# Which chunks of an adjacency matrix are loaded in halves, in a graph attention layer on 8 cores

## The diff under test

In the kernel before, chunks 0 to 20 come whole and chunks 21 to 31 in halves. After the change, the seven chunks of a list come in halves and all others whole. The count that ACT waits for on the semaphore of second halves follows the list. The order of the chunks, the parts of the masks and the host's layout rule (by `PIECES_AT`) stay.

```diff
-SPLIT_FROM = 21
-PIECES_AT = {n: (0, CW) if n < SPLIT_FROM else (0, PW, CW) for n in range(NCH)}
+SPLIT = (10, 11, 17, 18, 22, 26, 28)
+PIECES_AT = {n: (0, PW, CW) if n in SPLIT else (0, CW) for n in range(NCH)}
...
         def raw_there(n, piece):
 
             if piece:
-                return raw_rest_in[n % RAW], 16 * sum(m % RAW == n % RAW for m in range(SPLIT_FROM, n + 1))
+                return raw_rest_in[n % RAW], 16 * sum(m % RAW == n % RAW and m <= n for m in SPLIT)
             return raw_in[n % RAW], 16 * (n // RAW + (n % RAW > 0))
```

## The computation

```python
# x: 8192 x 256 f32, adj: 8192 x 8192 int32 of 0 and 1
H = X @ W_fc + b_fc
s_src = H @ w_att[:d]
s_dst = H @ w_att[d:]
scores = s_src[:, None] + s_dst[None, :] + b_att
scores = jnp.where(A > 0, scores, NEG_INF)
alpha = jax.nn.softmax(scores, axis=1)
return alpha @ H
...
x = _layernorm(x + gnn(x, adj, W_fc, b_fc, w_att, b_att), axis=-1)
```

## Baseline

| What | Value |
|---|---|
| Time, median of 3 runs | 154.78 us (154.75 to 155.33) |
| The profiled execution's own time | 155.79 us |
| Its span, slowest core (core 6) | 154.0 us |
| Spans of the 8 cores | 152.2 to 154.0 us |
| Granted TensorE clock, mean of a core | 0.990 to 0.999 |
| PE busy | 136.6 us (89%) |
| ACT busy | 116.0 us (75%) |
| DVE busy | 115.9 us (75%) |
| Bytes moved by DMA | 43.50 MB, mean 283 GB/s |
| DMA busy, between 5 and 127 us | 9 tenths or more in every slice |
| Loads of chunks | 21 of 1024 KB, 22 of 512 KB |
| From issue to landing, median | 17.4 us and 16.5 us |

### Its profile

How to read it: one execution, slowest core, us unless ns; L and a number is a source line. 1 busy time by engine, 2 the same in 40 slices (tenths; PEclk the granted TensorE clock), 3 DMA queues, 4 the chain that set the end, 5 groups by cost and what they waited for, 6 DMA issues and landing times.

```text
span 154.0 us, 3328 instructions; the slowest of 8 cores (152.2 to 154.0 us)
## 1 busy us (share of the span) xinstructions
PE 136.6 (89%) x1191; PEld 116.8 (76%) x1191; DVE 115.9 (75%) x400; ACT 116.0 (75%) x186; POOL 27.3 (18%) x53
## 2 busy tenths in 40 slices
PE   7968839957999878999999999999999999999950
PEld 7857628746888667888888788888886877899830
DVE  1379496697639399889897989895967759758791
ACT  3244669587999784989979689999886899864540
POOL 4300300500070000071000050025000700005260
PEclk9999999999999999999999999999999999999995
DMA  5999999999999999999999999999999997000024
GB/s 158 234 313 304 343 346 321 335 330 349 332 330 326 333 361 330 347 332 318 344 341 334 342 326 318 352 330 334 320 345 333 326 343 252 34 0 0 26 121 139
DMA packets 9235, 43.50 MB, mean 283 GB/s; under 512 B 1024, under 2 KB 1280, under 8 KB 6528
## 3 DMA queue, kind: packets, MB, share of 16 engines
q1 hardware_dynamic: 9216, 43.26, 84.5%
HBM read 42.21 MB, written 1.05 MB: 281 GB/s over the span
## 4 chain that ended last, share of the span: by engine, by line
DMA 67%; PE 12%; ACT 7%; DVE 6%; issue 3%; POOL 1%; SPq 1%; ACTq 0%; POOLq 0%
DMA raw<-in_adjT 67%; PE banks L876 7%; ACT mask L508 6%; DVE G L638 2%; PE banks L293 2%; PE banks L299 2%; ACT G L488 2%; PE banks L266 1%; DVE mask L725 1%; POOL e L454 1%; DVE xsum L665 1%; DVE y L309 1%; DVE stats L314 1%; POOL rstd L327 0%; SPq L400 0%
## 5 line engine op out<-in xcount | busy, mean ns | idle before, releaser
L876 PE MATMUL banks<-G,mask 128*128 128x257 f16 x1024 | 117.8, 273 | 9.5 <-ACT mask L508 5.6
L876 PEld LDWEIGHTS banks<-G,mask 128*128 128x128 f16 x1024 | 98.2, 97 | 26.4 <-issue 9.6
L508 ACT ACTIVATE mask<-raw,step_bias 128x1024 f16<-128x1024 int32 (+1 forms) x71 | 70.2, 1033 | 15.7 <-DMA raw<-in_adjT 15.4
L454 POOL TENSOR_TENSOR e<-euler,above 128x4 f32<-128x4 f32 (+1 forms) x15 | 18.2, 1225 | 99.0 <-DVE above L623 99.0
L638 DVE SCALAR_TENSOR_TENSOR G<-x_all,e,G 128x256 f16<-128x256 f32 x64 | 26.9, 481 | 8.3 <-ACT G L488 8.3
L488 ACT ACTIVATE G<-x_all,e 128x256 f16<-128x256 f32 x64 | 27.2, 496 | 3.2 <-POOL e L454 2.6
L596 DVE CUSTOM_DVE_ANT_0 junk_dve<-x_all,wd 128x256 bf16<-128x256 f32 x60 | 21.6, 420 | 0.6 <-DMA x_all<-in_x_nodes 0.4
L646 DVE TENSOR_SCALAR banks<-banks,e 128x257 f32<-128x257 f32 x28 | 11.7, 486 | 8.7 <-PE banks L876 4.9
L665 DVE TENSOR_TENSOR xsum<-xsum,x_all 128x1024 f32<-128x1024 f32 x14 | 17.1, 1220 | 0.0
L498 ACT ACTIVATE banks<-banks,e 128x257 f32<-128x257 f32 x28 | 10.6, 435 | 0.1
L327 POOL TENSOR_TENSOR rstd<-mv,mhalf 128x1 f32<-128x1 f32 x8 | 4.5, 566 | 21.3 <-DVE mv L318 21.2
(11 more groups left out here) (85 smaller groups left out, 73.1 us busy)
## 6 DMA issues: line engine op xcount, KB each, us to landing
raw<-in_adjT SPq DMA_DIRECT2D x21, 1024.0 KB, 17.4
raw<-in_adjT SPq DMA_DIRECT2D x22, 512.0 KB, 16.5
x_all<-in_x_nodes SPq DMA_DIRECT2D x16, 512.0 KB, 17.0
out<-y SPq DMA_DIRECT2D x1, 512.0 KB, 3.6
consts<-in_W_att SPq DMA_DIRECT2D x1, 259.5 KB, 2.6
out<-y SPq DMA_DIRECT2D x1, 256.0 KB, 3.3
out<-y SPq DMA_DIRECT2D x2, 128.0 KB, 2.6
```

The costliest lines, as they stand in the source:

```text
L454: nc.gpsimd.tensor_tensor(e[:, cols], euler[:, 0:JT + with_factor], above[:, cols], ALU.pow).then_inc(e_set, 1)
L508: nc.scalar.activation(mask[:, n % MSK, at], raw[:, n % RAW, at], ACT.Sigmoid, bias=step_bias[:, 0:1], scale=200.0).then_inc(mask_set, 1)
L876: return nc.tensor.matmul(bank(h * IT + i)[:, 0:E1], mask[:, n % MSK, at:at + P], g_slot(b)[:, t, part, 0:E1], start=(b == 0 and t == 0 an ...
```

## Measured

Slower: a run takes 1.0% more time than it did.

The change makes the kernel slower by 1.0%: the ratio of its time to that of the kernel before is 1.0102 (95% interval 1.0082 to 1.0123), about 1.6 us. Its median is 156.91 us over 22 runs (155.85 to 157.81), that of the kernel before, run beside it, 155.54 us over 22 runs. The kernel before read 154.78 us in its first three runs; the ratio is the safer number. One of the 22 executions of the kernel before took 168.07 us; the ratios leave such slow executions out.

A forecast was written before the change was run, and what follows sets the result against it. Bounds in turn: masks waiting for edges around 60 us, TensorE from 65 us, near the end ScalarE waiting for landings. 1.25 - 0.34 = 0.9 us, taken as 0.7, on 154.78 us gave 155.5 us, range 154.0 to 156.6.

The forecast's parts named there:

- That bytes and work stay the same: Whole kernel: the change moves no bytes away and adds none.
- That the early halves win about a microsecond: Chunks 10 and 11: masking first halves before second halves land is worth at most the two waits, about 1.2 us.
- That the lead lasts through chunks 12 to 23: After chunks 10 and 11: the matmuls of chunks 12 to 23 run up to 1 us earlier.
- That chunks 24 and 25 are paid for by that lead: First masks near 109.4 and 113.8 us, where TensorE wants about 109 and 112.2; this mostly spends the early lead.
- That TensorE only waits for ScalarE's mask of the second half of chunk 28: Before the last run at 129.25 us: TensorE waited for just this mask, and 0.32 us more for factors behind it.
- That chunk 27's masks push the second half of chunk 28: Near the end: about 1.25 us more ScalarE work, less 0.34 us idle; that mask starts about 125.8 instead of 124.92 us.
- The further 0.2 us: At the end: 0.7 us taken instead of 0.9, as seven other cores end up to 1.8 us earlier, maybe with slack.

## Afterwards

### Why the prediction was right in its direction and too small

The change slowed the kernel by 1.0% (1.6 us); the prediction had 0.7 us. The main cause is that a chunk (1 MB of the adjacency matrix) which comes whole close to the end can't be masked until all of it has landed, about 1.6 us after its first half had landed before, and that neither ScalarE, which makes the masks, nor TensorE, which multiplies them, has idle time left behind it to make that up. The two were shown one at a time. With chunk 27 alone made whole in the kernel before, the kernel took 157.07 us beside 155.92, a ratio of 1.0064 (1.0030 to 1.0098); there ScalarE's work sets the end. With all of the change but chunk 27, which stayed in halves, it took 156.95 us beside 155.77, a ratio of 1.0065 (1.0034 to 1.0096); there TensorE stops ahead of chunk 23, in some cores of 24 or 25 too, and runs without a stop from then on. With chunks 24, 25 and 27 in halves, and the rest of the change made, the ratio was 1.0024 (1.0002 to 1.0047).

Point by point:

- **That bytes and work stay the same** held: 43.50 MB in both, and a whole chunk 27 landed at 120.06 us in the mean of the cores where its second half had landed at 120.12. A whole chunk 23 landed at 104.82 us in place of 104.06.
- **That the early halves win about a microsecond** held: TensorE ended chunk 11 at 63.68 us in place of 65.03, a lead of 1.35 us. **That the lead lasts through chunks 12 to 23** is the first step that failed. It was 0.66 us after chunk 12 (masked only when it had landed) and 0.20 us after chunk 21, and after chunk 23 TensorE was 0.99 us behind. Chunks 21 and 23 also came whole, and the prediction put no price on them: it priced only 24, 25 and 27. In the changed kernel TensorE stopped for 0.79 to 1.56 us ahead of chunk 23 in six of the eight cores. With the early halves alone added to the kernel before, the ratio was 1.0008 (0.9973 to 1.0044): no gain from the lead can be seen.
- **That chunks 24 and 25 are paid for by that lead**, at no cost to the end, failed with it. There was no lead to spend, and TensorE left chunk 25 at 117.53 us in place of 116.11. But it was not these two chunks that stopped it: in seven of the eight cores it had no stop ahead of either, as it was late already. Where chunk 23 of the changed kernel was put back in halves, the stop moved to chunk 25 (0.42 to 1.55 us in all eight cores) and the ratio stayed at 1.0084 (1.0053 to 1.0116). So the stop ahead of chunk 23 hides the one that 24 and 25 would bring, and the other way round. By the ratios, halves for 24 and 25 are worth 0.41 points (1.0065 with only 27 in halves, 1.0024 with all three), with an uncertainty of 0.38 (estimated from the two intervals); by the mean of the cores' spans, 0.5 us. How they bring it is open, as TensorE ended chunk 28 at much the same time in the traces of these two kernels (128.79 and 128.51 us).
- **That TensorE only waits for ScalarE's mask of the second half of chunk 28** before its last run, so that lateness of its own does no harm, was wrong as a path. In five of the eight cores of the changed kernel, the slowest among them, it did not stop at all once it had begun chunk 25, and its last run still began late, at 130.11 us in place of 129.25. Its idle time had been only 0.1 to 0.6 us in the last 10 us before that run in the kernel before, too little to take in a delay of a microsecond. The weights of the next block, from which the next factors are made, came late as well (122.33 us in place of 121.04), because a matmul for their maximum stands in the middle of chunk 26's products. But that chain is as long as TensorE's own work beside it, 10.0 us, so it adds at most 0.1 us of its own.
- **That chunk 27's masks push the second half of chunk 28** was right as a mechanism. In the slowest cores of the two traces it came true nearly to the digit, 124.92 us becoming 125.78 where 125.8 was forecast, but that is partly luck: the two are different cores, the weights were late there too, and in the mean of the cores it went from 123.88 to 124.97 us. The price agrees too: chunk 27 alone, made whole in the kernel before, cost 1.0 us (0.5 to 1.5), where the prediction had 0.9 us. One reading in that sum was weak. It was 1.25 us of work less 0.34 us of idle time, and the idle time was read from one core, the slowest of the profiled execution. There the second half of chunk 28 happened to land at 124.90 us, in the mean of the cores at 123.44. In core 0 of the same execution, timeline of ACT, no mask of chunk 28 waits for anything:

```profile
118.99 2.37 ACT L508 ACTIVATE mask<-raw,step_bias 128x512 f16<-128x512 int32 x3 [0.79 <-DMA raw<-in_adjT]
121.29 0.91 ACT L488 ACTIVATE G<-x_all,e 128x256 f16<-128x256 f32 x2
122.14 1.34 ACT L508 ACTIVATE mask<-raw,step_bias 128x512 f16<-128x512 int32 x2
123.39 0.49 ACT L488 ACTIVATE G<-x_all,e 128x256 f16<-128x256 f32 x1
123.79 1.13 ACT L508 ACTIVATE mask<-raw,step_bias 128x1024 f16<-128x1024 int32 x1
```

  Ahead of the mask of the second half six of the other seven cores have no idle time at all and one has 0.04 us; ahead of the first half's, two have 0.11 and 0.26 us. The further 0.2 us were taken off because the other cores ended earlier and might have more slack; ahead of this mask they had less. The runs can't tell 0.7, 0.9 and 1.25 us apart at this place.

So the terms were: chunk 27, forecast 0.9, measured 1.0 us alone; TensorE's lateness from the other whole chunks, forecast 0, measured 0.65% or 1.0 us with chunk 27 in halves. They don't add up fully, since each hides part of the other: together 1.6 us. The level did its part too. The forecast of 155.5 us was built on 154.78, and the kernel before took 155.54 us over 22 runs. With the forecast 0.7 us on that level the time would have been 156.2 us, and with the measured 1.0% on the old level 156.4, both inside the range; together they put it above. A change of more than twice the forecast one is a miss of the mechanism all the same.

The Trainium skill, in the page "DMA: Bandwidth & Descriptors", section "Why a DMA increments its semaphore by 16 and not by 1", says that a transfer is spread over up to 16 engines which finish independently, and that only the full count means that all has landed. The trace of the kernel before agrees: the sixteen increments for a second half came 3.3 us apart from first to last (median of the 88 second halves in all cores; 2.3 to 5.5 us), while 512 KB at the 335 GB/s of that stretch is 1.6 us of transfer. The 5.5 us are those of chunk 28 in core 6, the very landing that made its 0.34 us of idle time. A consumer waits for the last of the sixteen. So one core's 0.34 us is no allowance for eight.

What stays open: chunks 24 and 25 were not tried one by one, nor chunks 21 and 23 together, nor the last three chunks, whose masks start 0.6 to 2.3 us after they have landed whole, in the mean of the cores, and so have little visible wait to lose. With 24, 25 and 27 in halves the mean of the cores' spans was still 0.62 us above the kernel before, and chunk 23 alone made whole in the kernel before cost nothing that can be seen (1.0012, 0.9984 to 1.0039). What makes up that rest is not shown.

### What to carry to other kernels

Where a transfer is split so that work on the first part can begin, the split is worth at most the head start, and only at those transfers whose consumer is waiting for them. Near the end, where nothing behind can make the time up, every such place counts, but not each for itself: with one cured, the stop can move to the next. So list all transfers that the change touches and price each one, by the consumer's idle time in all cores and not in the slowest alone. Then ask how much idle time the engine has left behind the stop. If it has none, its lateness goes through to the end by its own work, whatever other chains start from it. A lead won early against a stream of transfers is lost again at the next wait for that stream.

### What the runs showed of the hardware

Splitting transfers cost no bandwidth that can be seen here: with 43 loads of chunks or with 39 the stream ran at about 335 GB/s from 85 to 128 us (327 to 341 GB/s before and 328 to 345 after, in three stretches of each of the eight cores), and the last chunk landed at 132.67 us before and 132.09 after, mean of the cores. The time from issue to landing hardly depends on size either: 17.0 us for 1024 KB and 16.3 us for 512 KB, medians after.

```profile
raw<-in_adjT SPq DMA_DIRECT2D x25, 1024.0 KB, 17.0
x_all<-in_x_nodes SPq DMA_DIRECT2D x16, 512.0 KB, 17.3
raw<-in_adjT SPq DMA_DIRECT2D x14, 512.0 KB, 16.3
```

What I had not expected is how far the sixteen parts of one transfer lie apart, more than twice the time that its bytes take.
